# A transformer block with adaptive norms: the setup before the first attention tile rebuilt

**Profile.** The page is one execution under the profiler, slowest core; times in us unless marked ns, Lnnn a source line. Parts: engine busy times, 40 slices in busy tenths (PEclk is TensorE's granted clock), DMA queues, the critical chain, the costliest instruction groups (busy, mean ns, idle before and its releaser), DMA issues.

```text
span 266.8 us, 3868 instructions; the slowest of 8 cores (263.4 to 266.8 us)
## 1 busy us (share of the span) xinstructions
PE 246.0 (92%) x1244; PEld 203.3 (76%) x1244; DVE 212.9 (80%) x560; ACT 143.9 (54%) x390; POOL 83.0 (31%) x90
## 2 busy tenths in 40 slices
PE   7796989879699599999999999999999999999984
PEld 7584767557687488888888888888888887888864
DVE  2489698999999998788797979777576867896764
ACT  4563765496256574736474745654363445446421
POOL 2031001287336645133240505223040413432220
PEclk9999599999799979999999999999999999999999
DMA  6999948844210010101101010101101010110012
GB/s 114 300 323 300 331 109 260 292 153 160 79 41 2 0 39 0 42 2 39 41 2 39 0 42 0 39 1 43 39 0 42 0 39 0 43 39 31 8 42 79
DMA packets 10679, 21.06 MB, mean 79 GB/s; under 512 B 1294, under 2 KB 1550, under 8 KB 10660
## 3 DMA queue, kind: packets, MB, share of 16 engines
q1 hardware_dynamic: 10372, 20.82, 24.9%
q10 hardware_dynamic: 288, 0.01, 0.1%
HBM read 16.63 MB, written 4.19 MB: 78 GB/s over the span
## 4 chain that ended last, share of the span: by engine, by line
PE 67%; DVE 16%; DMA 8%; ACT 5%; issue 3%; SPq 1%; DVEq 0%; ACTq 0%
DMA stage<-wmodT 8%; PE bank_o L306 5%; PE bank_o L308 5%; PE bank_o L307 5%; PE bank_v L306 5%; PE bank_v L307 5%; PE bank_v L308 5%; DVE stage L800 4%; PE bank_t L512 3%; PE bank_s L306 3%; PE bank_s L308 3%; PE bank_s L307 3%; PE bank_y L306 3%; PE bank_y L308 3%; PE bank_y L307 3%
## 5 line engine op out<-in xcount | busy, mean ns | idle before, releaser
L572 ACT ACTIVATE bank_t<-bank_t,modc 128x128 f32<-128x128 f32 x116 | 42.9, 433 | 9.3 <-PE bank_t L318 6.6
L734 ACT ACTIVATE soft<-bank_s,neg_max 64x128 f32<-64x128 f32 x64 | 22.7, 357 | 28.2 <-DVE neg_max L1027 28.0
L1169 POOL TENSOR_TENSOR x_sb<-x_sb,r_row 128x512 f32<-128x512 f32 x16 | 20.8, 1304 | 47.0 <-DVE kap L989 47.0
L1091 POOL TENSOR_TENSOR rstd<-ve,minus_half 128x1 f32<-128x1 f32 x12 | 7.1, 588 | 64.3 <-DVE ve L761 64.3
L306 PE MATMUL bank_v<-vo_w,hT 128*128 128x512 f32 x68 | 26.7, 392 | 0.0
L307 PE MATMUL bank_v<-vo_w,hT 128*128 128x512 f32 x68 | 26.6, 392 | 0.0
L308 PE MATMUL bank_v<-vo_w,hT 128*128 128x512 f32 x68 | 26.5, 390 | 0.0
L563 ACT ACTIVATE pT<-bank_s 128x256 fp32r<-128x256 f32 x16 | 6.1, 384 | 34.6 <-PE bank_s L489 34.6
L306 PE MATMUL bank_o<-ff_w,h2T 128*128 128x512 f32 x60 | 23.8, 396 | 0.9 <-DVE h2T L753 0.9
L308 PE MATMUL bank_o<-ff_w,h2T 128*128 128x512 f32 x60 | 23.4, 390 | 0.0
L307 PE MATMUL bank_o<-ff_w,h2T 128*128 128x512 f32 x60 | 23.4, 389 | 0.0
(11 more groups left out here) (261 smaller groups left out, 706.2 us busy)
## 6 DMA issues: line engine op xcount, KB each, us to landing
stage<-wmodT SPq DMA_DIRECT2D x6, 1024.0 KB, 9.6
x_sb<-x SPq DMA_DIRECT2D x16, 256.0 KB, 6.3
out<-x_sb SPq DMA_DIRECT2D x15, 256.0 KB, 2.1
x_sb<-wv_wo SPq DMA_DIRECT2D x4, 512.0 KB, 12.2
x_sb<-wq_wk SPq DMA_DIRECT2D x3, 512.0 KB, 8.8
stage<-wT SPq DMA_DIRECT2D x1, 1024.0 KB, 11.7
x_sb<-wq_wk SPq DMA_DIRECT2D x2, 256.0 KB, 3.1
r_row<-bo SPq DMA_DIRECT2D x1, 256.0 KB, 8.5
```

The source lines that it names most:

```text
L572: last = act.activation(bank[:, chunk(k)], bank[:, chunk(k)], ACT.Identity, bias=modc[:, bias, k:k + 1], scale=modc[:, scale, k:k + 1])
L734: last = act.activation(dst[rows, keys], scores[rows, keys], ACT.Exp, bias=neg_max[rows, half + w:half + w + 1], scale=SCALE, accum_out=su ...
L1091: pool.tensor_tensor(rstd1[:, t:t + 1], ve1[:, t:t + 1], minus_half[:, 0:1], ALU.pow).then_inc(rstd1_made, 1)
L1169: pool.tensor_tensor(xt, xt, r1_row[:], ALU.add).then_inc(r1_added, 1)
```

**Old kernel.**

| | before |
|---|---|
| median of 3 runs, us | 269.01 (268.81 to 270.32) |
| the profiled execution: its time, us | 268.59 |
| its span on the slowest core, us | 266.8 |
| PE busy, us (share) | 246.0 (92%) |
| DVE busy, us (share) | 212.9 (80%) |
| ACT busy, us (share) | 143.9 (54%) |
| POOL busy, us (share) | 83.0 (31%) |
| granted TensorE clock, mean | 0.974 |

**Reference program.**

```python
mod = (_silu(L0_c) @ L0_wmod).reshape(L0_c.shape[0], 6, 1, -1)
sa, ca, ga, sb, cb, gb = (mod[:, 0], ..., mod[:, 5])
ga = (2 * (ga >= 0) - 1) * jnp.maximum(jnp.abs(ga), 0.25)      # gb alike
h = _layernorm(x) * (1 + ca) + sa
x = x + ga * attn(h, Wq, bq, Wk, bk, Wv, bv, Wo, bo)
h = _layernorm(x) * (1 + cb) + sb
x = x + gb * ffn(h, W, b, lora_down, lora_up, down_aux, up_aux)

# attn: q, k, v = h @ W + b; windows of 128 rows that start every 64 rows,
#   softmax(q k^T / sqrt(32)) v in each, mean over the windows of a row, then @ Wo + bo
# ffn:  h @ (W + up_aux @ (lora_up @ (lora_down @ down_aux))).T + b
```

**Change tried.**

- The first four tiles are normed and transposed as a group: each of four banks holds one 128-feature chunk of all four tiles, so that one 512-wide activation with one scale and bias modulates a chunk of four tiles. Their projections stand before the loop, which now begins at s = 0.
- Tiles 4 to 7 get their variances as a group and are normed by ScalarE instead of VectorE.
- The sums for the second norm (CB, SB) are made of GpSimd's multiply and ScalarE's accumulating copy, before the loop.
- Both low-rank factors and the product of the value bias stand before the loop; the gate is multiplied into the finished feed-forward weight sum, no longer into the two parts.
- Splits of the pairs Wq/Wk and Wv/Wo are one 1024-wide instruction each (but the first).
- Loads are in another order and at other places; x tiles 8 to 15 are loaded one after another. 18 warm-up matmuls instead of 10.

```diff
-WARM = 10
+WARM = 18
-FIRST = 4 - T1
...
-        steps = range(FIRST, LAST + 1)
+        steps = range(0, LAST + 1)
...
@@ sync: loads, after wq_wk, CA, x tiles 0 to 3
+                load_vo(0)
+                load_vo(1)
+                load_mod(SA, mod_1)
+                sp.wait_ge(qk_lo, 2)
+                load_vo(2)
+                sp.wait_ge(qk_lo, 3)
+                load_vo(3)
+                sp.wait_ge(mod_made, summed[CA])
+                load_mod(GA, mod_0)
+                sp.wait_ge(qk_lo, CH + 1)
+                load_mod(CB, late_w[0])
...
+                sp.wait_ge(vo_lo, 2)
+                for t in range(GROUP, 2 * GROUP):
+                    load_x(t)
+                sp.wait_ge(vo_lo, CH)
+                load_mod(SB, late_w[1])
+                sp.wait_ge(mod_made, summed[SA])
+                load_mod(GB, mod_1)
+                sp.wait_ge(mod_made, summed[GA])
+                sp.dma_start(wt_sb, wT.rearrange("(c p) n -> p c n", p=P)).then_inc(in_wt, 16)
...
+                sp.wait_ge(late_made, 2 * CH)
+                for t in range(RING, N):
+                    load_x(t)
...
@@ tensor
+                value_weights(0)
+                for t in range(GROUP):
+                    transpose_group(t)
+                for j in range(1, CH):
+                    value_weights(j)
...
+                pe.wait_ge(g_lo, CH)
+                for t in range(GROUP):
+                    if t >= 2:
+                        pe.wait_ge(u_lo, t - 1)
+                    project(t, range(CH)).then_inc(u_made, 1)
+                    if t == 0:
+                        row_from(z_rep, bank_t2, z_rep_made, 1, z_row_made)
+                    if t == 1:
+                        row_from(ga_rep, bank_t1, rep_made, ROW_GA, row_made)
...
+                row_product(bv_rep, lambda w, j: ff_w[:, w, j, :], bank_y[:], bvo_made)
...
@@ scalar
+                def modulate_group(k):
+                    act.activation(group_t[k][:], group_t[k][:], ACT.Identity, bias=modc[:, SA, k:k + 1],
+                                   scale=modc[:, CA, k:k + 1]).then_inc(g_made, 1)
+                    act.wait_ge(g_made, k + 1)
+                    high(hT[:, HI, k, HALF:HALF + GROUP * P], group_t[k][:], g_hi)
...
+                def late_sums(n):
+                    for k in range(CH):
+                        act.wait_ge(late_mult, n * CH + k + 1)
+                        act.activation(late_w[n][:, k, :], late_w[n][:, k, :], ACT.Copy,
+                                       accum_out=modc[:, LATE_ORDER[n], k:k + 1]).then_inc(late_made, 1)
...
+                for k in range(CH):
+                    modulate_group(k)
+                act.wait_ge(z_step, 2)
+                repeat(z_rep, z_ca[:]).then_inc(z_rep_made, 1)
+                late_sums(0)
+                act.wait_ge(ub_set, 2)
+                high_u(0)
...
+                normalise1(GROUP)
+                normalise1(GROUP + 1)
+                high_u(3)
+                late_sums(1)
+                split_gated_vo(2)
+                split_gated_vo(3)
...
+                modulate1(GROUP)
+                modulate1(GROUP + 1)
+                normalise1(GROUP + 2)
+                normalise1(GROUP + 3)
...
                     if s == 0:
-                        act.wait_ge(bvo_made, 1)
-                        act.wait_ge(mod_made, summed[SB])
-                        high(bvo_row, bank_y[:], bvo_taken)
+                        high_values(0)
+                        modulate1(GROUP + 2)
+                        modulate1(GROUP + 3)
...
@@ vector
-                    if s == -2:
-                        modulation(CB, stage[:, 0])
-                        add_one(CB)
...
-                        modulation(SB, stage[:, 0])
...
@@ gpsimd
+                def late_products(n):
+                    pool.wait_ge(in_mod[LATE_ORDER[n]], 16)
+                    for k in range(CH):
+                        pool.tensor_tensor(late_w[n][:, k, :], late_w[n][:, k, :], silu_row[:],
+                                           ALU.mult).then_inc(late_mult, 1)
...
+                rstd_group(0)
+                pool.wait_ge(silu_taken, 1)
+                late_products(0)
+                late_products(1)
+                rstd_group(1)
+                for n in range(CH):
+                    split_gated_vo(n)
...
                 def gate_ff(n):
+                    pool.wait_ge(ff_summed, n + 1)
+                    pool.wait_ge(row_taken, ROW_GB)
                     pool.tensor_tensor(wt_sb[:, n, :], wt_sb[:, n, :], gb_row, ALU.mult).then_inc(ff_gated, 1)
```

More of the change, by code:

```diff
@@ L127, in adaln_block_program @@
         as_cols = lambda row: row.rearrange("p (c m) -> p c m", c=CH)
+        as_row = lambda tile: tile.rearrange("p c m -> p (c m)")
         silu_rep = as_cols(junk[:])
-        Z_REP, GA_REP, DOWN, UP, LORA_UP, GB_REP, GB_ROW = range(RING, N - 1)
-        z_rep, ga_rep, gb_rep = [as_cols(x_sb[:, t, :]) for t in (Z_REP, GA_REP, GB_REP)]
-        down_sb, upT_sb, up_raw = x_sb[0:DDIM, DOWN, :], x_sb[0:UDIM, UP, :], x_sb[0:LORA, LORA_UP, :]
+        z_rep, ga_rep, gb_rep = as_cols(n1[:]), as_cols(n4[:]), as_cols(mod_1[:, 2])
+        down_sb, upT_sb = r1_row[0:DDIM], junk[0:UDIM]
+        late_w = x_sb[:, RING + GROUP:N, :], x_sb[:, RING:RING + GROUP, :]
         lora_in, lora_out = [h2T[0:LORA, 1, w].rearrange("p c m -> p (c m)") for w in (LO, HI)]
-        gb_row = x_sb[:, GB_ROW, :]
-        bvo_row = stage[:, 0, 0, :]
+        bvo_row, gb_row = mod_1[:, 0], mod_1[:, 1]
+        vo_gated = soft_row, n2[:], n3[:], soft_row
         ub_parts, z_parts = gate_row[:], z_row[:]
[L138 to L144, removed]
+        m_banks = bank_x, bank_u, bank_t2, bank_s
+        vo_banks = bank_s, bank_o, bank_y, bank_v
+        group_n = n1[:], n2[:], n3[:], n4[:]
+        group_t = bank_t1, bank_x, bank_u, bank_t2
+        ff_banks = bank_x, bank_o, bank_x, bank_o
         in_qk, in_vo = [[sem(f"in_{n}{j}") for j in range(CH)] for n in ("qk", "vo")]
@@ L241, in load_x, with load_vo @@
                     sp.dma_start(x_sb[:, t, :], x_t[t]).then_inc(x_in[t], 16)
-                for w in (1, 0):
-                    sp.dma_start(qk_raw[:, 0, w], qk_t[0][:, w]).then_inc(in_first[w], 16)
+                def load_vo(j):
+                    sp.dma_start(vo_raw[:, j], vo_t[j]).then_inc(in_vo[j], 16)
+                sp.dma_start(qk_raw[:, 0, 1], qk_t[0][:, 1]).then_inc(in_first[1], 16)
                 for j in range(1, CH):
                     sp.dma_start(qk_raw[:, j], qk_t[j]).then_inc(in_qk[j], 16)
-                load_mod(CA, stage[:, 0])
+                load_mod(CA, mod_0)
@@ L251, in _ @@
+                sp.wait_ge(silu_row_made, 1)
+                sp.dma_start(down_sb, down_aux).then_inc(in_down, 16)
+                sp.dma_start(upT_sb, up_auxT).then_inc(in_up, 16)
                 sp.dma_start(ld_cols[:], down_cols).then_inc(in_lora, 16)
                 sp.dma_start(lu_cols[:], up_cols).then_inc(in_lora, 16)
[L253 to L259, removed]
@@ L332, in row_product @@
                     last.then_inc(made, 1)
[L334 to L345, removed]
                 pe.wait_ge(id_made, 1)
@@ L374, in _ @@
                 pe.wait_ge(silu_taken, 1)
[L375 to L381, removed]
+                pe.wait_ge(z_taken, 1)
+                pe.wait_ge(ub_taken, 1)
+                for w, o in ((HI, bank_t1), (LO, bank_v)):
                     row = slice(w * HALF, w * HALF + 1)
@@ L474, in _ @@
                     t = s + U
-                    if has(t):
+                    if has(t) and t >= GROUP:
                         if t % GROUP == 0:
-                            pe.wait_ge(h1_lo, t + GROUP)
-                        if t == 0:
-                            pe.wait_ge(row_taken, 1)
-                        elif t > 1:
+                            pe.wait_ge(*split_before(t + GROUP - 1))
+                        if t == GROUP + 1:
+                            pe.wait_ge(ff_summed, 3)
+                        if t == GROUP:
+                            pe.wait_ge(row_taken, ROW_GB)
+                        if t >= GROUP + 2:
                             pe.wait_ge(u_lo, t - 1)
                         project(t, range(0, CH // 2))
-                    if s in (1, 2):
-                        ff_weights(s + 1)
                     t = s - 1
@@ L529, in _ @@
                     t = s + T1
-                    if has(t) and s != 0:
+                    if has(t) and s > 0:
                         transpose_n1(t)
-                    if s == -1:
-                        pe.wait_ge(vog_made, CH)
-                        row_from(gb_rep, bank_o, rep_made, ROW_GB, row_made)
-                    if s == 0:
-                        pe.wait_ge(pool_init, 2)
-                        pe.wait_ge(vog_lo, CH)
-                        values(0)
                     t = s
@@ L628, in _ @@
                     repeat(hi, bias_c[:, which, :]).then_inc(rep_hi, 1)
```

(97 more changed lines are left out.)

582 lines of the change are left out of this document (232 added, 350 removed).

**After the run.** Change in run time: +2.7%.

| | before | after |
|---|---|---|
| median of 4 runs each, us | 268.91 (267.53 to 270.32) | 276.21 (275.83 to 276.76) |
| ratio after to before, 95% interval | | 1.0273 (1.0216 to 1.0329) |
| the profiled execution: its time, us | 268.59 | 275.83 |
| its span on the slowest core, us | 266.8 | 274.0 |
| spans of the eight cores, us | 263.4 to 266.8 | 266.3 to 274.0 |

The change costs 7.3 us. Where 263.0 us was forecast, 276.2 us came, outside the range of 257.5 to 268.5 us.

The account below looks back on a forecast made before the run. No engine alone was taken as the limit up to about 100 us, VectorE nearest. Scores about 9 us earlier, less 3 us given back, leave 6 us: 269.0 - 6 = 263.0 us, range 257.5 to 268.5 us.

Parts of the forecast that it names:

- Where the gain can be: Up to about 100 us: no engine alone limits, VectorE comes nearest; only TensorE's idle and slow time can be gained.
- The scores of the first tile 9 us earlier: Before the first scores: VectorE sheds about 8.6 us, bringing them from 68.93 us about 9 us earlier, to 60 us.
- I give back a third, 3 us: Crowded first stage: TensorE waits again on ScalarE's modulations of tiles 6 and 7 and feed-forward weights, losing 3 us.
- The rival in which GpSimd's products hold up ScalarE: Before the projections' splits: GpSimd's products, 10.4 us, land late, ScalarE waits, TensorE idles; about 272 us; slower by over 0.5%: 0.12.

Follow-up runs that it names:

- the two loop edits alone: Changed kernel with step 0 reordered on ScalarE and VectorE and the third low-rank chunk in another bank, Wq's load not put back: ratio to before 0.9972.

**Why the prediction was wrong.**

**The main cause.** The change costs 7.3 us because TensorE stands idle and then runs at half clock in the first steps of the main loop: from 66 to 110 us it was busy 33.8 us at a mean granted clock of 0.84, before 38.0 us at 0.92. With ScalarE's and VectorE's instructions of step 0 put in another order and one bank exchanged, no work added or removed, the changed kernel took 8.1 us less (ratio to before 0.9972 instead of 1.0273). A late start of the first weight product is the second cause: with one load put back alone, 4.2 us less, while the same load moved alone in the kernel before costs nothing (ratio 0.9982). Both mended, the kernel is 4.5 us faster than before (ratio 0.9834, 0.9790 to 0.9879).

**Where the gain can be: right.** It said that the change acts up to about 100 us, that no engine alone is the limit there, and that only TensorE's idle and slow time can be won. From the first feed-forward product to the end both kernels take 164 us.

**The scores of the first tile 9 us earlier: a size that was off.** They were forecast at 60 us, since VectorE sheds eight sums and four normalisations, 8.6 us. They came at 65.8 us on the slowest core, 3.1 us earlier than before (60.5 to 65.8 us over the eight cores, before 66.6 to 69.4 us). Two things took the rest. The first is the late start: the biases landed at 11.4 us because 256 KB of weights went ahead of them on the same queue, ScalarE waited for them in order, and the product of Wq and Wk ended at 26.5 us, before at 19.4 us (medians of the eight cores: 25.0 and 21.6 us). With that load put back it ended at 21.9 us and the scores came at 62.6 us. The diff showed both halves, the load on ScalarE's queue and the copies of the biases ahead of the second split, and the prediction priced neither. The second is read in the traces, not shown by a run: the work moved to GpSimd took part of VectorE's time back. On the slowest core six short VectorE instructions that ran while GpSimd made its products took 7.5 us where they otherwise take 1.3 us, and all six lie on the chain that leads to the first scores. On the three cores of the same run where none of them was slowed the scores began at 60.5 to 62.4 us; on the five where they lost 2.1 to 6.2 us, at 61.0 to 65.8 us, later in the order of that loss. With the load put back they lost only 1.9 us on the slowest core, so that run's gain may hold a part of this.

**"I give back a third, 3 us" in the first stage: this step failed.** The prediction named the crowded first stage and ScalarE's modulations of tiles 6 and 7, but took 3 us off as a share of the gain, and not from a count of what stands in the queues. Between the first scores and the first feed-forward product the changed kernel takes 44.3 us, 10.5 us more than before. The kernel before had its first four projections and the norms, transposes and splits of tiles 4 to 7 interleaved over the steps -3 to 0; the changed one has the projections behind it when the loop begins at step 0, and the splits of tiles 4 and 5 and all of tiles 6 and 7 still ahead. The next projection needs all four tiles 4 to 7, so TensorE had little else to do: it waited 2.05 and 3.15 us for VectorE's splits of tiles 4 and 5, which stood in VectorE's queue behind a query bias and the row maxima and, tile 5, behind the softmax weights too, and ScalarE modulated tiles 6 and 7 only after the exponentials. With that order turned round alone the kernel took 5.8 us less.

**The bank was not seen at all.** The prediction has no term for it. The diff makes the projection of tile 5 wait for the third sum of the feed-forward weights, which uses the same bank, and VectorE makes that sum at the end of its step. TensorE waited 3.50 us, and its next projection took 5.9 us where the one before took 3.2. With that chunk in another bank alone the kernel took 3.4 us less.

**The rival in which GpSimd's products hold up ScalarE: its time was nearer, its mechanism wrong.** It gave 272 us by way of products that arrive late before the splits of the projections. In the trace ScalarE made its first four late sums without waiting (42.2 to 44.7 us) and waited 3.75 us afterwards for TensorE's projection; the second four (60.8 to 63.4 us) ran without a wait as well. The slower time came from the loop's first steps. GpSimd's products did cost time, but on VectorE, by the slowed instructions above. No run took the late sums away, so how much they cost in all stays open.

**What to carry to other kernels.**

Work that is moved out of a pipeline's lead-in to before it must bring along what the next stage waits for: list, for the first instruction that needs a whole group, what each engine still has in its queue ahead of it, in order. A bank that two streams share is a wait at the pace of the slower engine; look for it wherever a diff adds a wait of its own to one step. And a small load that an in-order engine waits for early belongs ahead of the large ones on its queue, or the instruction that needs it behind the work that does not.

**What the runs showed of the hardware.**

**Some of VectorE's smallest instructions took about seven times as long beside GpSimd.** GpSimd's products of the changed kernel, and then six of VectorE's instructions in the same time, five of them on 4 elements a partition (start us, us):

```profile
36.38 6.44 POOL L1138 TENSOR_TENSOR x_sb<-x_sb,r_row 128x512 f32<-128x512 f32 x4 [11.91 <-DMA x_sb<-wmodT]
46.05 5.34 POOL L1138 TENSOR_TENSOR x_sb<-x_sb,r_row 128x512 f32<-128x512 f32 x4 [3.23 <-DMA x_sb<-wmodT]
```

```profile
39.09 1.24 DVE L968 TENSOR_TENSOR z_ca<-bias_products,modc 128x4 f32<-128x4 f32 x1
40.26 1.33 DVE L971 CUSTOM_DVE_ANT_0 bias_prod<-bias_products,modc,bias_sum 128x4 f32<-128x4 f32 x1
...
46.54 1.13 DVE L858 TENSOR_SCALAR sign_c<-modc 128x4 f32<-128x4 f32 x1
...
47.77 1.15 DVE L861 TENSOR_SCALAR size_c<-size_c 128x4 f32<-128x4 f32 x1
48.95 1.21 DVE L863 SCALAR_TENSOR_TENSOR gate_c<-sign_c,size_c 128x4 f32<-128x4 f32 x1
50.19 1.48 DVE L983 COPY n<-gate_c 128x512 f32<-128x512 f32 x1
```

The kernel before has the first two at 0.16 and 0.22 us; the next three take 0.17, 0.17 and 0.16 us in the changed kernel at 63 us, where GpSimd is idle, and the copy 0.43 us in the run with the load put back, where it came after GpSimd's product. The six together: 7.54 us against 1.31 us, 6.2 us more. Whether they are hit is a matter of when they run: on three cores of the same run none was slowed. This is the copy with the load put back:

```profile
44.09 0.43 DVE L983 COPY n<-gate_c 128x512 f32<-128x512 f32 x1
```

On the slowest core they lie on the chain that ended last (start us, us, what):

```profile
39.17 1.16 DVE z_ca L968
...
50.19 1.48 DVE n L983
```

Not every short instruction in that time was slowed: a sum over one input (41.52 us) and one that reads a single tensor twice (47.59 us) took 0.15 us each. The Trainium skill (GPSIMD Engine Reference, Specifications) says that GpSimd shares its SBUF interfaces with VectorE, and that instructions of VectorE with two SBUF inputs or in a two-port mode contend for them; the trace agrees for the three that read two inputs (z_ca, bias_prod, gate_c) and for the sum over one input, which was not slowed, and shows that an instruction of 4 elements pays about 1 us for it, most of the 1.5 us of one GpSimd product. That the other three slowed ones ran in a two-port mode no run here shows.

**Two kilobytes behind 256.** On ScalarE's queue c landed 3.1 us after issue in the kernel before, and 7.9 us after it with 256 KB of Wq issued ahead, 7.3 us in the kernel before with that load alone (over the eight cores 2.8 to 3.8, 7.0 to 7.9 and 6.4 to 7.4 us). The Trainium skill (Trainium Kernel Development and Optimization, Key Constraints) says that loads issued by different engines run on the same 16 DMA engines and only the issue time is saved; the trace agrees that the second queue gained nothing here: in the changed kernel the first block of Wq landed 3.4 us after issue on ScalarE's queue, and that of Wk 3.2 us after issue on SyncE's; in the kernel before, with both on SyncE's queue, it was 3.1 us (median of the two).

**The cores part before the first scores, not in the loop.** In the changed kernel the spans of the eight cores differ by 7.7 us. Their first scores differ by 5.3 us (60.5 to 65.8 us), the stretch from there to the first feed-forward product by 2.6 us (41.9 to 44.5 us), and the rest by 0.2 us. From 10 to 30 us the granted clock was 0.83 on three cores, 0.91 on three and 1.00 on two, and those two were the first to reach the scores (60.5 and 61.0 us). With the two loop edits alone the clock was 1.00 on every core from 66 to 110 us, and the spans still differed by 4.5 us; with the load put back as well, by 1.7 us. The metric takes the slowest core, so it pays for what the worst of the eight pays in such a start.
